# Two-layer graph convolution on a computed graph: warm-up products, bias copy, scales and the order of the split work

### What does this kernel compute?

```python
h = jnp.maximum(_layernorm(x, axis=-1), 0.0)          # x: (32, 256, 1024)
x = x + _L0_gnn_ref(h, adj, b1, adj, b2)

def _L0_gnn_ref(x, W1, b1, W2, b2):
    adj = _construct_adj(x, 8)   # hubs: the top columns of the mean feature vector, joined to all
    xr = jnp.swapaxes(x, 1, 2)
    h = jax.nn.relu(_gc(xr, adj, W1, b1))
    h = _gc(h, adj, W2, b2)
    return jnp.swapaxes(h, 1, 2)

def _gc(x, adj, W, b):
    deg = adj.sum(axis=2, keepdims=True)
    h = x @ W.T + b
    return jnp.einsum('bij,bjh->bih', adj / deg, h)
```

### Which lines change?

- PE has 7 warm-up products instead of 12; the first float32 product comes ahead of the weights; fewer parts of the first product stand between the column sums.
- VectorE copies the biases behind the first statistics.
- The sum of the two half rows (`join_sums`) leaves the gather and comes early on POOL.
- The bound's copy, on which the scales wait, comes ahead of the ranking.
- POOL gives two low parts (`h_low`) to VectorE and gathers sample 0 first.
- Set-asides, high parts and bias additions are dealt anew among the three engines. The groups of hubs stay (0, 1) and (2, 3).
- A `gather` is defined on ACT as well, and is not called.

```diff
-        PE_ORDER = (('warm', 12), ('bias',), ('raw',), ('bound_row',),
-                    ('weights',), ('first',), ('colsum', 0), ('gemm1_k1', 0, 0),
-                    ('colsum', 1), ('gemm1_k1', 0, 1), ('colsum', 2), ('gemm1_k0', 1, 0),
-                    ('colsum', 3), ('bound_all',), ('gemm1_k1', 1, 0), ('gemm1', 1, 1),
-                    ('gemm1', 2, 0), ('gemm1_k0', 2, 1), ('hubs', 0), ('gemm1_k1', 2, 1),
-                    ('gemm1_k0', 3, 0), ('hubs', 1), ('gemm1_k1', 3, 0), ('gemm1', 3, 1),
-                    ('flag',), ('gemm2', 0, 0), ('gemm2', 0, 1), ('gemm2', 1, 0),
+        PE_ORDER = (('warm', 7), ('bias',), ('raw',), ('first',),
+                    ('weights',), ('bound_row',), ('colsum', 0), ('gemm1_k1', 0, 0),
+                    ('colsum', 1), ('gemm1_k1', 0, 1), ('colsum', 2), ('bound_all',),
+                    ('colsum', 3), ('gemm1', 1, 0), ('gemm1', 1, 1), ('gemm1', 2, 0),
+                    ('hubs', 0), ('gemm1', 2, 1), ('gemm1', 3, 0), ('gemm1_k0', 3, 1),
+                    ('hubs', 1), ('gemm1_k1', 3, 1), ('gemm2', 0, 0), ('flag',),
...
# gather (all engines' helper)
-            if n == 0:
-                eng.wait_ge(s_half, 1)
-                eng.tensor_tensor(hub_h[:, 0, 0, T:T + 1], half_sum[:, 0:1], half_sum[:, 1:2],
-                                  ALU.add).then_inc(s_hubs[n], 1)
...
# POOL
+            def join_sums():
+                pool.wait_ge(s_half, 1)
+                pool.wait_ge(s_h[0][0], 1)
+                pool.tensor_tensor(hub_h[:, 0, 0, T:T + 1], half_sum[:, 0:1], half_sum[:, 1:2],
+                                   ALU.add).then_inc(s_hubs[0], 1)
...
             norm(0, 1)
-            add_bias2(0, 0)
             norm(1, 0)
             norm(1, 1)
+            h_high(1, 0)
+            join_sums()
             norm(2, 0)
-            h_high(1, 1)
             norm(2, 1)
             norm(3, 0)
             norm(3, 1)
-            h_low(1, 1)
-            h_low(2, 0)
             scales()
             hubs[1] = hub_registers(pool, 1)
             hubs[0] = hub_registers(pool, 0)
+            gather(pool, hubs[0], 0)
             gather(pool, hubs[1], 1)
-            gather(pool, hubs[0], 0)
...
             hub_values(0)
             set_hubs(0, hubs[0])
-            g_high(1, 0)
+            g_high(1, 1)
             hub_values(1)
             set_hubs(1, hubs[1])
-            g_high(2, 0)
             hub_values(2)
             set_hubs(2, hubs[2])
+            add_bias2(3, 1)
...
# ACT
+            h_half()
             raw_back(0)
             raw_back(1)
+            h_tile(0, 0)
             weights_scaled()
-            h_half()
-            h_tile(0, 0)
-            weights_high()
+            add_bias2(0, 0)
             h_tile(0, 1)
             h_tile(1, 0)
+            weights_high()
             h_tile(1, 1)
+            h_high(1, 1)
             h_tile(2, 0)
-            h_high(1, 0)
             h_tile(2, 1)
             h_tile(3, 0)
             h_tile(3, 1)
+            set_aside(0, 0)
+            colsum_back(0)
             h_high(2, 0)
+            h_high(2, 1)
             set_aside(0, 1)
-            colsum_back(0)
-            add_bias2(0, 1)
-            set_aside(1, 0)
+            h_high(3, 0)
+            add_bias2(1, 1)
             h_high(3, 1)
-            h_high(3, 0)
-            add_bias2(3, 0)
             add_bias2(1, 0)
             set_aside(2, 0)
...
# DVE
             identity()
-            bias_copy()
             bn_part(0, 0, 0)
             bn_part(0, 0, 1)
             bn_end(0, 0)
+            bias_copy()
             row_scales()
...
-            weights_low()
-            h_low(1, 0)
-            set_aside(0, 0)
             bound_largest()
             bound_power()
             bound_inverse()
+            weights_low()
+            h_low(1, 0)
+            bound_copy()
+            h_low(1, 1)
             rank_quarters(0)
-            bound_copy()
             rank_values(0)
             rank_places(0)
-            h_high(2, 1)
+            h_low(2, 0)
             h_low(2, 1)
             set_aside(1, 1)
-            h_low(3, 0)
+            set_aside(1, 0)
             h_low(3, 1)
             bias1(0)
+            h_low(3, 0)
             hub_rows(0)
             hub_excess(0)
-            g_high(0, 0)
+            set_aside(2, 1)
+            g_low(0, 1)
             g_low(0, 0)
+            least(0)
+            doubts(0)
             bias1(1)
-            g_low(0, 1)
-            least(0)
             hub_rows(1)
...
```

More of the change, by code:

```diff
@@ L505, in _ @@
             hubs[0] = hub_registers(pool, 0)
+            gather(pool, hubs[0], 0)
             gather(pool, hubs[1], 1)
-            gather(pool, hubs[0], 0)
+            hubs[3] = hub_registers(pool, 3)
             hubs[2] = hub_registers(pool, 2)
-            hubs[3] = hub_registers(pool, 3)
+            gather(pool, hubs[3], 3)
             gather(pool, hubs[2], 2)
-            gather(pool, hubs[3], 3)
             hub_values(0)
             set_hubs(0, hubs[0])
-            g_high(1, 0)
+            g_high(1, 1)
             hub_values(1)
             set_hubs(1, hubs[1])
-            g_high(2, 0)
             hub_values(2)
             set_hubs(2, hubs[2])
+            add_bias2(3, 1)
             hub_values(3)
@@ L565, in colsum_back, with gather @@
                                          ).then_inc(s_csread, 1)
+            def gather(n):
+                for t, v in enumerate(hub_registers(act, n)):
+                    ins = nc.scalar.activation(hub_h[:, :, n, t:t + 1], h_f32[:, n, :, bass.ds(v, 1)], ACT.Copy)
+                ins.then_inc(s_hubs[n], 1)
             def h_half():
@@ L638, in _ @@
             h_tile(3, 1)
+            set_aside(0, 0)
+            colsum_back(0)
             h_high(2, 0)
+            h_high(2, 1)
             set_aside(0, 1)
-            colsum_back(0)
-            add_bias2(0, 1)
-            set_aside(1, 0)
+            h_high(3, 0)
+            add_bias2(1, 1)
             h_high(3, 1)
-            h_high(3, 0)
-            add_bias2(3, 0)
             add_bias2(1, 0)
             set_aside(2, 0)
+            g_tile(0, 1)
             g_tile(0, 0)
-            g_tile(0, 1)
             g_high(0, 1)
-            set_aside(2, 1)
+            g_high(0, 0)
+            g_tile(1, 1)
             g_tile(1, 0)
-            g_tile(1, 1)
-            g_high(1, 1)
+            g_high(1, 0)
             set_aside(3, 0)
             set_aside(3, 1)
+            g_tile(2, 1)
             g_tile(2, 0)
+            g_high(2, 1)
+            g_high(2, 0)
+            add_bias2(0, 1)
             g_tile(3, 1)
-            g_tile(2, 1)
-            g_high(2, 1)
             g_tile(3, 0)
+            g_high(3, 1)
             g_high(3, 0)
+            add_bias2(2, 0)
             add_bias2(2, 1)
-            add_bias2(1, 1)
-            add_bias2(3, 1)
-            add_bias2(2, 0)
+            add_bias2(3, 0)
             def any_act(n):
@@ L927, in _ @@
             bn_part(1, 0, 1)
+            bn_end(1, 0)
             bn_part(1, 1, 0)
-            bn_end(1, 0)
             bn_part(1, 1, 1)
+            bn_end(1, 1)
             bn_part(2, 0, 0)
-            bn_end(1, 1)
             bn_part(2, 0, 1)
+            bn_part(2, 1, 0)
             bn_end(2, 0)
-            bn_part(2, 1, 0)
             bn_part(2, 1, 1)
@@ L939, in _ @@
             bn_part(3, 0, 1)
+            bn_end(3, 0)
             bn_part(3, 1, 0)
-            bn_end(3, 0)
             bn_part(3, 1, 1)
             bn_end(3, 1)
-            weights_low()
-            h_low(1, 0)
-            set_aside(0, 0)
             bound_largest()
@@ L949, in _ @@
             bound_inverse()
+            weights_low()
+            h_low(1, 0)
+            bound_copy()
+            h_low(1, 1)
             rank_quarters(0)
-            bound_copy()
             rank_values(0)
             rank_places(0)
-            h_high(2, 1)
+            h_low(2, 0)
             h_low(2, 1)
             set_aside(1, 1)
-            h_low(3, 0)
+            set_aside(1, 0)
             h_low(3, 1)
             bias1(0)
+            h_low(3, 0)
             hub_rows(0)
             hub_excess(0)
-            g_high(0, 0)
+            set_aside(2, 1)
+            g_low(0, 1)
             g_low(0, 0)
+            least(0)
+            doubts(0)
             bias1(1)
-            g_low(0, 1)
-            least(0)
             hub_rows(1)
-            doubts(0)
+            g_low(1, 1)
             g_low(1, 0)
-            g_low(1, 1)
             output(0, 0, 0)
@@ L973, in _ @@
             output(0, 0, 1)
+            g_low(2, 1)
+            flag_out()
+            g_low(2, 0)
             output(0, 1, 0)
-            g_low(2, 0)
             output(0, 1, 1)
-            g_low(2, 1)
             output(1, 0, 0)
-            g_high(3, 1)
+            output(1, 0, 1)
+            output(1, 1, 0)
+            g_low(3, 1)
             g_low(3, 0)
[L981 to L984, removed]
```

### Where does the old version spend its time?

The page is one execution under the profiler, slowest core; times in us unless marked ns, Lnnn a source line. Parts: engine busy times, 40 slices in busy tenths (PEclk is TensorE's granted clock), DMA queues, the critical chain, the costliest instruction groups (busy, mean ns, idle before and its releaser), DMA issues.

```text
span 77.4 us, 1171 instructions; the slowest of 8 cores (75.4 to 77.4 us)
## 1 busy us (share of the span) xinstructions
PE 60.7 (78%) x308; PEld 31.1 (40%) x308; DVE 53.4 (69%) x125; ACT 46.7 (60%) x66; POOL 44.0 (57%) x136
## 2 busy tenths in 40 slices
PE   0199910999999999998059999999999399999100
PEld 0199800743433354442053474344444144446000
DVE  4500299999999137999208869699799999647400
ACT  1500035959995999999305999999999960000000
POOL 5000027787888989989985152998888983000000
PEclk9999998579999999999995799999999999999975
DMA  0889999961000000000000000000516064867450
GB/s 17 248 142 298 309 332 324 343 243 47 0 0 0 8 0 4 0 0 4 0 0 0 0 4 0 0 8 0 235 55 256 0 271 184 358 252 261 161 156 4
DMA packets 3169, 8.76 MB, mean 113 GB/s; under 512 B 340, under 2 KB 856, under 8 KB 3160
## 3 DMA queue, kind: packets, MB, share of 16 engines
q1 hardware_dynamic: 3152, 8.65, 32.5%
q10 hardware_dynamic: 8, 0.00, 0.0%
HBM read 4.46 MB, written 4.19 MB: 112 GB/s over the span
## 4 chain that ended last, share of the span: by engine, by line
POOL 24%; PE 22%; ACT 21%; issue 11%; DVE 10%; POOLq 3%; ACTq 0%; DVEq 0%
PE ps_ring L1210 14%; ACT g_f L614 9%; PE ps_ring L1258 7%; ACT h_f L583 7%; POOL rstd L402 4%; ACT g_f L601 4%; DVE stats L759 3%; POOL h_split L439 3%; POOL g_split L464 3%; POOL sc_raw L422 2%; POOL hub_h L329 2%; POOLq L317 2%; POOL u_split L451 2%; PE ps_mv L1242 1%; POOL x_sb L479 1%
## 5 line engine op out<-in xcount | busy, mean ns | idle before, releaser
L1210 PE MATMUL ps_ring<-g_split,w_t 128*128 128x512 f16 (+1 forms) x102 | 21.1, 367 | 1.2 <-POOL g_split L464 1.2
L1171 PE MATMUL ps_ring<-h_split,w_t 128*128 128x512 f16 x72 | 17.8, 406 | 0.0
L1210 PEld LDWEIGHTS ps_ring<-g_split,w_t 128*128 128x128 f16 x102 | 9.8, 98 | 12.2 <-issue 1.7
L913 DVE SCALAR_TENSOR_TENSOR h_f<-ps_ring,sc,x_sb 128x512 f32<-128x512 f32 (+1 forms) x17 | 11.7, 711 | 2.4 <-PE ps_ring L1210 2.3
L1171 PEld LDWEIGHTS ps_ring<-h_split,w_t 128*128 128x128 f16 x72 | 7.4, 107 | 9.2 <-issue 2.6
L898 DVE SCALAR_TENSOR_TENSOR g_split<-g_f,hub_g,g_split 128x1024 f16<-128x1024 f32 x8 | 10.1, 1278 | 1.0 <-POOL g_split L471 1.0
L759 DVE BATCH_NORM_STATS2 stats<-x_sb 128x6 f32<-128x512 f32 x16 | 10.0, 665 | 0.0
L583 ACT ACTIVATE h_f<-x_sb,nmr,rstd 128x1024 f32<-128x1024 f32 x7 | 8.7, 1239 | 1.9 <-POOL nmr L403 1.9
L1258 PE MATMUL ps_ring<-ident 128*128 128x128 f32 x24 | 5.5, 427 | 3.5 <-DVE rows_used L718 3.5
L595 ACT ACTIVATE x_sb<-x_sb,bias_t 128x1024 f32<-128x1024 f32 x7 | 7.6, 1133 | 0.0
L401 POOL TENSOR_SCALAR nrm<-meanvar 128x1 f32<-128x1 f32 x8 | 1.5, 191 | 10.5 <-DVE meanvar L764 10.0
(11 more groups left out here) (111 smaller groups left out, 82.0 us busy)
## 6 DMA issues: line engine op xcount, KB each, us to landing
x_sb<-x SPq DMA_DIRECT2D x7, 512.0 KB, 10.7
out<-h_f SPq DMA_DIRECT2D x6, 512.0 KB, 2.8
out<-h_f SPq DMA_DIRECT2D x3, 256.0 KB, 3.3
x_sb<-x SPq DMA_DIRECT2D x2, 256.0 KB, 3.4
adj_sb<-adj SPq DMA_DIRECT2D x1, 256.0 KB, 6.0
out<-h_f SPq DMA_DIRECT2D x2, 128.0 KB, 3.6
bias_rows<-b ACTq DMA_DIRECT2D x2, 1.0 KB
```

The lines of the kernel that those rows point to most:

```text
L913: V.scalar_tensor_tensor(result[:, n, m, cols], place(n, m, cols), sc_raw[:, 2:3] if n in G_F32 else sc2[:, m:m + 1], x_sb[:, n, m, cols], ...
L1171: ins = MM(unit("gemm1", n, m)[:, hf], w[:, m * P:(m + 1) * P], src[:, hf * HALF:(hf + 1) * HALF], start=k == 0 and z == 0, stop=k == KT - ...
L1210: ins = MM(place(n, m, cols), w[:, m * P:(m + 1) * P], src[:, cols], start=z == 0, stop=z == len(terms) - 1)
```

### What were the times without the change?

| what | value |
|---|---|
| time, median of 3 runs | 79.13 us (78.83 to 79.43) |
| profiled execution | 79.64 us |
| its span on the slowest core (core 4) | 77.4 us |
| PE, DVE, ACT, POOL busy | 60.7, 53.4, 46.7, 44.0 us |

### What was predicted before the run?

One chain was taken to bound the end: statistics, h, column sums, ranking, hub gather, first-layer bias, then g and its splits. 79.13 - 3.3 (head start) - 3.3 (scales) + 1.5 (given back) = 74.0 us, range 72.0 to 76.8.

### Did it help?

Faster: a run takes 6.5% less time than it did.

The kernel after takes 74.2 us (median; 73.71 to 75.28), the kernel before 79.02 us beside it. The ratio is 0.9355, with a 95% interval of 0.9262 to 0.9447: 4.8 us or 6.5% faster. Some executions of every kernel are slower than its others; the ratios leave them out, and where two times stand in brackets behind a median, they are of the runs that are not. The profiled execution has a span of 71.9 us on its slowest core (core 6), where it was 77.4 us (core 4).

The account below looks back on a forecast made before the run.

Parts of the forecast that it names:

- The head start by fewer warm-up products and a later bias copy: From VectorE's idle start to the ranking: last statistics at about 19.5, ranking at about 25 instead of 28.31; 3.3 us gained.
- The scales ahead of the ranking: Between ranking's end (31.96) and gather (36.07): scales over before the ranking ends, about 0.8 us register reading left; 3.3 us gained.
- The give-back of 1.5 us behind the bias step: After the first bias step: PE's unfinished first product, ScalarE's nearly gapless work and VectorE's added work return 1.5 us.
- The lower clock as the way to slower: Up to the ranking: fewer warm-ups drop PE's clock, roughly 15 us of work at half speed, about 81 us; slower: 0.05.
- The store tail: At the kernel's end, after the second product: the store tail stays at 5.4 us.

### Why was the prediction right in its total, and where its terms were wrong?

The prediction said 74.0 us, and 74.2 us was measured. The main cause of the 4.8 us is that TensorE no longer idles behind the column sums, the products on which the ranking of the hubs waits: 0.4 us instead of 4.7, the medians of the cores. The column sums also end 2.2 us sooner (26.3 instead of 28.5). Against that stand 1.3 us for six products that now come behind the column sums and 1.7 us because 36 products behind them run partly at half clock. Neither an earlier start (77.71 and 78.0 us in two runs) nor the early scales (80.93 us) gave this when put into the kernel before alone. Undone one at a time in the kernel after, the early scales with their two low parts brought back 2.6 us of idle time, and the tail of TensorE's list 1.7 us. That is together what was saved, though whether they simply add up was not tried, and that the rest of the new dealing lets the early scales pay is argued, not shown.

- **The head start by fewer warm-up products and a later bias copy, with fewer products between the column sums (a term of 3.3 us).** The prediction had the last statistics at 19.5 and the ranking at 25. The loads set the pace as it said, but the statistics ended at 20.5 and the ranking started at 26.4 (medians), 2.2 us earlier than before. The step that failed is that nothing new would stand between statistics and ranking: POOL's last shift took 2.13 us instead of 0.27, beside two subtracts of VectorE with both inputs in SBUF. With one more wait that keeps VectorE off until the shift is done, the kernel after took 72.04 us instead of 74.2. With twelve warm-up products and the early bias copy put back, it took 74.96 us, with an interval that overlaps the kernel after's: the early start's own worth is about 0.5 us by the ratios and not resolved. Without it POOL's last shift took 0.26 us and the 36 products behind the column sums 7.94 us, so the block and the lower clock had taken most of it. Put into the kernel before alone, the head start brought the ranking 2.8 us forward and the time down by some 1.4 us only (77.71 and 78.0 us in two runs), since the scales then held the gather.
- **The scales ahead of the ranking (a term of 3.3 us).** It was the gap of 4.1 us between the ranking's end and the gather, less 0.8 us for reading the registers, a figure that no row shows. That gap is of one core, the slowest, where three one- and two-column steps of the scales took 1.85, 1.26 and 1.09 us instead of 0.2 to 0.3. On six of the eight cores of the kernel before it was 2.38 us, and it is 2.38 us in the kernel after: that long is what the reading of sixteen registers seems to take, and before, the scales were just over in time. So the term was worth nothing on most cores. This part alone made the kernel before slower (80.93 us, ratio 1.0217). It matters once the ranking ends sooner: taken back out of the kernel after, it cost 3 us (77.25 us), with the gather 5.5 us behind the ranking. That this is near 3.3 us is luck: the gather came only 1.8 us later, and the rest came with the lower clock behind TensorE's longer wait. What the prediction left out is the gather itself: its first sixteen copies took 2.03 us instead of some 4.1, as VectorE's two-input subtracts no longer stood beside them.
- **The give-back of 1.5 us behind the bias step.** The prediction expected the stretch behind the first layer's bias step to lose 1.5 us of the gain, and it had the wrong sign. The first bias step moved by 3.7 us (medians), not by 6.6, and the end of the second product by 4.4, so 0.8 us more was gained behind it. The prediction named one wait of TensorE there, of 1.23 us, where the cores idled 4.7 us behind the column sums. With three moves in the kernel before (the early scales, the bias step ahead of VectorE's subtracts, a part of the first product behind the column sums) the first hub products came 1.8 us sooner, but 3.8 us of idle time were left, now ahead of later items, and the time was 78.35 us. With only the tail of TensorE's list put back in the kernel after (the flag ahead of the second product, the second hub products two parts of a product earlier), TensorE stood idle for 2.05 us on every core, and two runs took 76.87 and 77.21 us, some 3 us more.
- **The lower clock as the way to slower.** The prediction feared that with fewer warm-up products TensorE would run the float32 products at the lower clock. The granted clock from 8 to 18 us rose instead, from 0.66 to 0.83 on the cores before to 1.00 on all after, as the gap of 3.5 to 3.7 us ahead of these products shrank to 1.2 us or less. The lower clock did come, but elsewhere: not for want of warm-up but from the waits inside the column sums, with a granted clock of 0.50 (1.2 GHz) from 24 to 30 us on the slowest core, and 36 products in 9.6 us instead of 7.9. Filling those waits with idle products kept the clock there at 1.00 and ended the second product some 1.3 us sooner on seven of eight cores; the time itself, 74.27 us, showed no gain.
- **The end.** The store tail was taken as 5.4 us and was 4.7 (71.9 less 67.2).

So two terms of 3.3 us were too big, by 1.1 us and by nearly all, and the third had its sign wrong; they came out at the right total by cancelling. Which of the other re-dealt items (set-asides, high parts, bias additions, the order of g) carry how much was not separated.

The Trainium skill, "SBUF — State Buffer", section "Who interferes with whom", says that a VectorE instruction with two SBUF inputs contends with a GpSimd instruction that reads SBUF, and that the port pair which the two engines share is an exclusive lock. The runs agree: 2.13 against 0.27 us for the shift, and eight gather copies in 3.06 us beside two subtracts against 1.04 us without.

### What carries over to other kernels?

Where one engine is to be kept full, add up its idle time on every core, behind the last point that all work passes, and ask of each moved item which of those waits it ends; here a start brought forward mostly moved the wait to a later item in the list. Read a gap on several cores before it goes into a sum: 4.1 us on the slowest core was 2.4 us on six others. And place VectorE's two-input subtracts away from the short POOL steps that others wait for.

### What did the runs show of the hardware beyond what was expected?

- A POOL operation on one column took 2.13 us because it met two subtracts of VectorE back to back (21.32 to 23.72 on core 6); it did not get in between them. One wait for it on VectorE was worth 2.2 us of the time.
- In the kernel before, a POOL step of one or two columns that began within 0.2 us of VectorE's FIND_INDEX8 (4 x 1032, 1.2 us) took 1.8 to 2.0 us on every core and ended just behind the cast that follows it on VectorE. The same kind of step takes 0.2 to 0.3 us in the kernel after, where the scales are over before the ranking. Which of the two VectorE instructions holds it was not separated.
- Between the ranking's end and the first gather copy lie 2.37 to 2.39 us on every core of the kernel after, in which POOL's engine is idle. In its list only two loads of eight registers from SBUF stand there; that they fill this time is read from the code and was not tried alone.
- TensorE with waits of 0.5, 0.7 and 2.5 us between short column sums fell to a granted clock of 0.50 (core 6), and with idle products in them it stayed at 1.00. On core 0, which had only the wait of 2.48 us, the clock fell too (0.58 from 27 to 30 us).
- The granted clock does not show everything: it reads 1.00 over the first products, yet fourteen warm-up records of 128 columns took 3.32 us at the start, and eighteen of the same kind, as idle products between column sums later, 2.27 us. Why is open.
